# Token-row quadratic norms, their matrix made in the recurrent stage, and another order on VectorE

**Profiler page.** How to read it: one execution, slowest core, us unless ns; L and a number is a source line. 1 busy time by engine, 2 the same in 40 slices (tenths; PEclk the granted TensorE clock), 3 DMA queues, 4 the chain that set the end, 5 groups by cost and what they waited for, 6 DMA issues and landing times. The chain is left out here.

```text
span 509.2 us, 11468 instructions
## 1 busy us (share of the span) xinstructions
PE 317.1 (62%) x4185; PEld 219.5 (43%) x4185; DVE 316.5 (62%) x956; ACT 250.5 (49%) x559; POOL 139.4 (27%) x126
## 2 busy tenths in 40 slices
PE   4499799724137665668999958510066969699200
PEld 3264355312015434446777738410023747577200
DVE  0026579898988786763656640998853464534575
ACT  1123233200326687768999922847534545434264
POOL 1000627181444466530000000430020444431300
PEclk9569576656566798757999985965557988889855
DMA  4724610000010001111222224100000000000005
GB/s 107 146 59 124 138 41 1 3 1 1 0 24 24 24 24 26 44 36 28 70 73 67 73 74 93 43 0 1 1 0 0 1 0 1 1 1 0 0 21 145
DMA packets 34604, 19.30 MB, mean 38 GB/s; under 512 B 2976, under 2 KB 33728, under 8 KB 34560
## 3 DMA queue, kind: packets, MB, share of 16 engines
q1 hardware_dynamic: 34560, 18.71, 15.2%
HBM read 12.04 MB, written 6.65 MB: 37 GB/s over the span
## 5 line engine op out<-in xcount | busy, mean ns | idle before, releaser
L798 ACT ACTIVATE Pb<-ps 128x1024 f32<-128x1024 f32 x64 | 61.9, 1022 | 4.5 <-PE ps L1550 4.0
L726 ACT ACTIVATE hsT<-ps 128x32 f32<-128x32 f32 x128 | 25.2, 197 | 78.0 <-PE ps L1410 78.0
L1479 PE MATMUL ps<-ident,UP 128*128 128x128 f32 x64 | 13.7, 354 | 66.6 <-POOL UP L702 38.2
L1502 PE MATMUL ps<-wqkv_sb,uT 128*128 128x384 f32 x64 | 32.5, 649 | 22.4 <-ACT uT L740 22.4
L1410 PE MATMUL ps<-hsT,wh_sb 128*32 128x32 f32 x1016 | 40.5, 232 | 6.7 <-ACT hsT L726 4.7
L1479 PEld LDWEIGHTS ps<-ident,UP 128*128 128x128 f32 x64 | 9.6, 181 | 71.7 <-issue 47.0
L1410 PEld LDWEIGHTS ps<-hsT,wh_sb 128*32 128x32 f32 x1016 | 24.9, 127 | 36.1 <-ACT hsT L726 35.6
L679 POOL TENSOR_TENSOR QK<-QK,ada 128x512 f32 (+1 forms) x8 | 12.2, 1527 | 102.5 <-DVE QK L1217 102.5
L1563 PE MATMUL ps<-Pb,Vb 128*32 128x128 f32 x1024 | 36.1, 284 | 2.7 <-DMA Vb<-v_scratch 2.0
L1645 PEld LDWEIGHTS ps<-w_sb,Pb 128*128 128x128 f32 x256 | 33.6, 206 | 4.3 <-issue 4.3
L1115 DVE COPY x_st<-ps 128x512 f32<-128x512 f32 x32 | 22.1, 692 | 21.1 <-PE ps L1563 21.1
(11 more groups left out here) (254 smaller groups left out, 794.8 us busy)
## 6 DMA issues: line engine op xcount, KB each, us to landing
v_scratch<-Vaug SPq DMA_DIRECT2D x8, 288.0 KB, 3.2
Vb<-v_scratch SPq DMA_DIRECT2D x32, 72.0 KB, 1.9
x_st<-in_x_dram SPq DMA_DIRECT2D x32, 64.0 KB, 2.8
X<-in_x_dram SPq DMA_DIRECT2D x8, 256.0 KB, 4.5
o_scratch<-ob SPq DMA_DIRECT2D x32, 64.0 KB, 1.6
QK<-o_scratch SPq DMA_DIRECT2D x8, 256.0 KB, 4.1
out_dram<-X SPq DMA_DIRECT2D x8, 256.0 KB, 3.0
ada<-ada_scratch SPq DMA_DIRECT2D x4, 384.0 KB, 6.0
```

Source lines behind the costliest of these rows:

```text
L726: A.activation(hsT[par][:, s * N:(s + 1) * N], ps[:, par, s * N:(s + 1) * N], ACT.Tanh).then_inc(h_ready, 1)
L798: A.activation(Pb[par][:, 2 * hf:2 * hf + 2, :, :].rearrange("p g j q -> p (g j q)"), ps[:, bank:bank + 2, :].rearrange("p g c -> p (g c)" ...
L1479: ins = turn(ps[:, bank, k * P:(k + 1) * P], UP[par][:, k, :], ident[:, :])
L1502: mm(ps[:, 2 + k, 0:3 * D], uT[par][:, k * P:(k + 1) * P], wqkv_sb[:, :], start=True, stop=True).then_inc(qkv_ps, 1)
```

**Timings so far.**

| what | value |
|---|---|
| median of 3 runs | 509.44 us (509.05 to 511.7) |
| the profiled execution, its own time | 511.02 us |
| its span in the trace | 509.2 us |
| mean granted TensorE clock, share of full speed | 0.746 |
| TensorE matmul busy | 317.1 us (62%) |
| VectorE busy | 316.5 us (62%) |
| ScalarE busy | 250.5 us (49%) |
| GpSimd busy | 139.4 us (27%) |

**Computes.**

```python
def plin(x, w, b):
    return expmap0(logmap0(x) @ w + b)
...
# x: (32, 128, 128); D = 128, FF = 512
x = x + _L0_cond_ref(x, cond, Wx, Wh, b)          # a recurrent scan: h = tanh(h @ Wh + x_t @ Wx + b)
...
# the second layer: attention in a hyperbolic space, then
xn = layer_norm(logmap0(x))
xm = expmap0(xn * (1 + sc_mlp) + sh_mlp)
ff = plin(plin(xm, w_f1, b_f1), w_f2, b_f2)
ff_t = g_mlp * logmap0(ff)
return mobius_add(residual, expmap0(ff_t))
```

**Modification.** G and the two vectors with b_f1 are made by TensorE at the end of the recurrent stage: the transposes of w_f1 stand in the last recurrent group, the products follow behind it, and ScalarE does the copies that VectorE did. Before, they stood behind the attention. w_f1 b_f1 becomes a 129th column of the matrix (times 2), and the rows UP get a 129th column of ones, filled once at the start by GpSimd.

The norm is then formed by token rows: four products of 128 tokens with the 129 columns, and four VectorE instructions that multiply by the rows UP and accumulate along each row. In the diff the ScalarE and VectorE parts come first, then TensorE's. The products with ones go, and so does their wait. Three of the four results lie in bank 5, the fourth in bank 0, which the transposes use too, so the transposes wait for VectorE's instructions.

VectorE's order in a group changes: new_x ahead of the clip factor of the norm, and the output of a group ahead of the sums of the group behind it.

```diff
-        UP = [sb(f"UP{i}", [P, TILES, D]) for i in range(2)]
+        UP = [sb(f"UP{i}", [P, TILES, D + 1]) for i in range(2)]
...
+        def z_place(k):
+
+            return ps[:, 5, k * (D + 1):(k + 1) * (D + 1)] if k < TILES - 1 else ps[:, 0, 0:D + 1]
...
             for i in range(2):
+                G.memset(UP[i][:, :, :], 1.0).then_inc(up_ones, 1)
...
             def clip_u3(j, par):
 
                 pool.wait_ge(ru_ready3, j // 2 + 1)
-                pool.wait_ge(uT_ps3, nn(j - 1))
-                G.tensor_tensor(UP[par][:, :, :], tiles(cols(U3, j, GW)), per_tile(RU, j), ALU.mult).then_inc(up_ready3, 1)
+                pool.wait_ge(zu_done, nn(j - 1))
+                G.tensor_tensor(UP[par][:, :, 0:D], tiles(cols(U3, j, GW)), per_tile(RU, j), ALU.mult).then_inc(up_ready3, 1)
...
+            act.wait_ge(w1T_ps, 1)
+            A.activation(w1T[:, :, 0:D], ps[:, 5, :].rearrange("p (c d) -> p c d", c=CHUNKS), ACT.Copy).then_inc(w1T_copied, 1)
+            A.activation(w1T[:, :, D], b1[:, :], ACT.Copy).then_inc(w1T_copied, 1)
+            act.wait_ge(gram_ps, 1)
+            A.activation(W1G[:, 0:D], ps[:, 6, 0:D], ACT.Copy).then_inc(gram_copied, 1)
+            A.activation(W1G[:, D:D + 1], ps[:, 6, D:D + 1], ACT.Copy, scale=2.0).then_inc(gram_copied, 1)
+            A.activation(B1S[:, :], ps[:, 6, D + 1:D + 2], ACT.Copy).then_inc(gram_copied, 1)
...
-            dve.wait_ge(w1T_ps, 1)
-            V.tensor_copy(w1T, ps[:, 6, :]).then_inc(w1T_copied, 1)
-            dve.wait_ge(gram_ps, 1)
-            V.tensor_copy(W1G[:, :], ps[:, 7, 0:D]).then_inc(gram_copied, 1)
-            V.tensor_scalar(W1B[:, :], ps[:, 7, D:D + 1], 2.0, None, ALU.mult).then_inc(gram_copied, 1)
-            V.tensor_copy(B1S[:, :], ps[:, 7, D + 1:D + 2]).then_inc(gram_copied, 1)
...
             def quadratic(j, par):
 
                 dve.wait_ge(z_ps, j + 1)
-                dve.wait_ge(ss_ps, nn(j - 1))
-                V.scalar_tensor_tensor(ZU[par], ps[:, 5, :], W1B[:, 0:1], uT[par][:, :], ALU.add, ALU.mult).then_inc(zu_done, 1)
+                for k in range(TILES):
+                    ins = V.scalar_tensor_tensor(spent[par][:, k, :], z_place(k), 1.0, UP[par][:, k, :], ALU.mult, ALU.mult, accum_out=ACC[:, par, k:k + 1])
+                ins.then_inc(zu_done, 1)
...
             def clip_v(j):
 
                 dve.wait_ge(rv_sqrt, j)
-                dve.wait_ge(ss_ps, j + 1)
-                V.tensor_scalar(RV[:, 0, :], ps[:, 5, 0:TILES], B1S[:, 0:1], EPS2, ALU.add, ALU.max).then_inc(rv_max, 1)
+                dve.wait_ge(zu_done, j + 1)
+                V.tensor_scalar(RV[:, 0, :], ACC[:, j % 2, :], B1S[:, 0:1], EPS2, ALU.add, ALU.max).then_inc(rv_max, 1)
...
                 if j + 1 < GROUPS:
                     quadratic(j + 1, 1 - par)
                     clip_v(j + 1)
-                    factor_v(j + 1, 1 - par)
                 if j + SHIFTED < GROUPS:
                     new_x(j + SHIFTED)
+                if j + 1 < GROUPS:
+                    factor_v(j + 1, 1 - par)
+                second(j, par)
                 if j > 0:
                     sum2(j - 1, 1 - par)
-                second(j, par)
                 if j % 2 and j + SHIFTED < GROUPS:
                     clip_pair3((j + 3) // 2)
...
+            def w1_transpose(c):
+
+                if c == 0:
+                    pe.wait_ge(ada_used, 2)
+                ins = turn(ps[:, 5, c * P:(c + 1) * P], w1_sb[:, c * P:(c + 1) * P], ident[:, :])
+                if c == CHUNKS - 1:
+                    ins.then_inc(w1T_ps, 1)
+
+            def w1_products():
+
+                pe.wait_ge(w1T_copied, 2)
+                for c in range(CHUNKS):
+                    mm(ps[:, 6, 0:D + 1], w1T[:, c, 0:D], w1T[:, c, :], start=c == 0, stop=c == CHUNKS - 1, skip_group_check=True)
+                for c in range(CHUNKS):
+                    ins = mm(ps[:, 6, D + 1:D + 2], b1[:, c:c + 1].broadcast_to([P, P]), b1[:, c:c + 1], start=False, stop=c == CHUNKS - 1,
+                             skip_group_check=True)
+                ins.then_inc(gram_ps, 1)
...
             pe.wait_ge(x1_added, GROUPS)
+            pe.wait_ge(gram_copied, 3)
...
             pe.wait_ge(pv_ps, N)
             pe.wait_ge(o_norm, N)
-            for c in range(CHUNKS):
-                ins = turn(ps[:, 6, c * P:(c + 1) * P], w1_sb[:, c * P:(c + 1) * P], ident[:, :])
-            ins.then_inc(w1T_ps, 1)
             o_transposes(0, 0)
-            pe.wait_ge(w1T_copied, 1)
-            for c in range(CHUNKS):
-                chunk = w1T[:, c * D:(c + 1) * D]
-                mm(ps[:, 7, 0:D], chunk, chunk, start=c == 0, stop=c == CHUNKS - 1, skip_group_check=True)
-            for c in range(CHUNKS):
-                mm(ps[:, 7, D:D + 1], w1T[:, c * D:(c + 1) * D], b1[:, c:c + 1], start=False, stop=c == CHUNKS - 1, skip_group_check=True)
-            for c in range(CHUNKS):
-                ins = mm(ps[:, 7, D + 1:D + 2], b1[:, c:c + 1].broadcast_to([P, P]), b1[:, c:c + 1], start=False, stop=c == CHUNKS - 1, skip_group_check=True)
-            ins.then_inc(gram_ps, 1)
...
             def quadratic(j, par):
 
                 pe.wait_ge(uT_copied3, j + 1)
-                pe.wait_ge(rv_max, j)
-                mm(ps[:, 5, :], W1G[:, :], uT[par][:, :], start=True, stop=True).then_inc(z_ps, 1)
-
-            def squared_norms(j, par):
-
-                pe.wait_ge(zu_done, j + 1)
+                pe.wait_ge(zu_done, j)
                 for k in range(TILES):
-                    ins = mm(ps[:, 5, k:k + 1], ZU[par][:, k * P:(k + 1) * P], ones[:, :], start=True, stop=True)
-                ins.then_inc(ss_ps, 1)
+                    ins = mm(z_place(k), uT[par][:, k * P:(k + 1) * P], W1G[:, :], start=True, stop=True)
+                ins.then_inc(z_ps, 1)
...
                 if last < 2:
                     quadratic(j + 1, 1 - par)
                     for c in range(CHUNKS - 1):
                         f1(j + 1, 1 - par, c)
-                    squared_norms(j + 1, 1 - par)
                 f2(j, par, 0)
                 if last < 2:
                     f1(j + 1, 1 - par, CHUNKS - 1)
                 f2(j, par, 1)
                 if not last:
+                    pe.wait_ge(zu_done, j + 2)
                     u_transposes(j + 2, par, 0, up_ready3, uT_copied3, j + 2, uT_ps3)
                 for k in range(2, TILES):
                     f2(j, par, k)
```

More of the change, by code:

```diff
@@ L220, in build @@
         RV = sb("RV", [P, 6, TILES])
-        W1G, W1B, B1S = sb("W1G", [P, D]), sb("W1B", [P, 1]), sb("B1S", [P, 1])
-        w1T = SQT[:, :, :, :].rearrange("p a k d -> p (a k d)")[:, 0:FF]
-        ZU = [vsq[i][:, 0:GW] for i in range(2)]
+        W1G, B1S, ACC = sb("W1G", [P, D + 1]), sb("B1S", [P, 1]), sb("ACC", [P, 2, TILES])
+        flat = [Tq[i][:, :, :, :].rearrange("p a k d -> p (a k d)") for i in range(2)]
+        w1T = flat[1][:, 0:CHUNKS * (D + 1)].rearrange("p (c d) -> p c d", c=CHUNKS)
+        spent = [flat[i][:, 0:TILES * (D + 1)].rearrange("p (k d) -> p k d", k=TILES) for i in range(2)]
         S2 = SQT[:, :, :, :].rearrange("p a k d -> p (a k d)")[:, FF:FF + 32 * NT].rearrange("p (i n) -> p i n", n=NT)
@@ L321, in build @@
         zu_done = sem("zu_done")
-        ss_ps = sem("ss_ps")
+        up_ones = sem("up_ones")
         vT_copied = sem("vT_copied")
@@ L578, in _ @@
             for i in range(2):
+                G.memset(UP[i][:, :, :], 1.0).then_inc(up_ones, 1)
+            for i in range(2):
                 G.memset(Vb[i][:, :], 0.0).then_inc(pool_const, 1)
@@ L631, in clip_u @@
                 pool.wait_ge(uT_ps, nn(j - 1))
-                G.tensor_tensor(UP[par][:, :, :], tiles(cols(U1, j, GW)), per_tile(RU, j), ALU.mult).then_inc(up_ready, 1)
+                G.tensor_tensor(UP[par][:, :, 0:D], tiles(cols(U1, j, GW)), per_tile(RU, j), ALU.mult).then_inc(up_ready, 1)
             def scale_k(j, par):
@@ L1321, in hidden @@
                     clip_v(j + 1)
-                    factor_v(j + 1, 1 - par)
                 if j + SHIFTED < GROUPS:
                     new_x(j + SHIFTED)
+                if j + 1 < GROUPS:
+                    factor_v(j + 1, 1 - par)
+                second(j, par)
                 if j > 0:
                     sum2(j - 1, 1 - par)
-                second(j, par)
                 if j % 2 and j + SHIFTED < GROUPS:
                     clip_pair3((j + 3) // 2)
-            dve.wait_ge(gram_copied, 3)
+            dve.wait_ge(up_ones, 2)
             quadratic(0, 0)
@@ L1460, in group @@
                         ada_piece(ada_at[s])
+                    if last and s in x_at:
+                        w1_transpose(x_at[s])
             group(0, 0, 1)
@@ L1471, in _ @@
                 h_transpose(GROUPS - 1, 1, k)
+            w1_products()
             def u_transposes(j, par, bank, ready, copied, copies, done):
@@ L1478, in u_transposes @@
                 for k in range(TILES):
```

(5 more changed lines are left out.)

**Outcome.** The kernel now needs 4.5% less time.

The changed kernel takes 486.35 us (median; 484.78 to 489.68), against 509.25 us of the kernel before in the same comparison: a ratio of 0.9553 (95% interval 0.949 to 0.9616), 22.9 us less. The profiled execution took 487.23 us, its span is 485.4 us, against 509.2 us of before.

The account below looks back on a forecast made before the run. TensorE was taken to bound the smooth feed-forward groups, VectorE's late product to hold it behind clip pairs. Gains 5.0 + 6.6 + 7.5 + 2.8 = 21.9 us, less about 1, give 21 us: 488 us, between 482 and 496.

Parts of the forecast that it names:

- The matrix: Behind the attention: made in the recurrent stage, where TensorE has gaps, the matrix leaves 5.0 us to be taken away.
- The products with ones: Feed-forward smooth groups, bounded by TensorE: four norm products of 0.95 us a group go, about 6.6 us over seven groups.
- The groups behind a clip pair: Feed-forward stage, two pairs: VectorE's late product and the slower rest cost 15 us; half counted as gain, 7.5 us.
- The end: After the last feed-forward product: the last group's output, held by the sums of the group before, starts earlier; 2.8 us go.
- The deduction of 1 us: Taken off the summed gain: about 1 us for longer VectorE work and the extra fills at the start.
- The rival: Feed-forward transposes waiting for VectorE's norms stall every group; all seven take 17.0 us, time near 535 us; slower 0.03.

**Why the prediction was right, and where its terms were off.**

The main cause of the measured 22.9 us is that TensorE no longer waits for VectorE's norms ahead of the feed-forward products in the two groups behind a clip pair. From the first product of such a group to that of the next, the two took 17.02 and 15.92 us before and 12.78 and 9.81 after, 10.4 us less together; with that wait alone put back into the changed kernel they took 14.97 and 15.04 us and the kernel 492.26 us. VectorE's new order has a part in it (below). The matrix (5.4 us), the other groups of the stage (4.6 us in all, for the most part products no longer made) and the end of the stage (3.0 us) make up the rest. The prediction of 488 us (482 to 496) named these four places, and the time came out 1.65 us from it, partly by luck: two of its terms missed in opposite directions.

**The matrix: 5.0 us predicted, 5.4 measured.** The prediction read it as the gap between the copy of the first transposes behind the attention and the products that read it. From these transposes to the first ones of the feed-forward stage the time fell from 66.08 to 60.67 us, and with the matrix moved alone it fell to 60.76 us. The same work, at the end of the recurrent stage, delayed nothing: the first products of the projections start at 138.31 us against 138.48 before. Here the gap that TensorE's own work had made was given back in full.

**The products with ones: 6.6 us predicted, about 4.5 measured.** This is the term that was mis-sized. The prediction multiplied 0.95 us by seven groups, as if TensorE bounded each. With four such products put back in each of seven groups, which nobody waits for, the stage grew by 3.5 us and the kernel by 2.5. They cost 0.76 to 1.11 us in each of five groups, about 4.5 us together, and nothing in the two behind a clip pair: there they only use up TensorE's wait for VectorE (0.39 and 0.38 us instead of 1.05 and 1.28). The group after the first of these two became 0.77 us shorter all the same, because TensorE, busy all through it in both kernels, had a granted clock of 1.00 instead of 0.83. Removed work on an engine is worth its own time only in the groups where no other engine ends the wait.

**The groups behind a clip pair: 7.5 us predicted, half of 15, and 10.4 measured.** The 15 us counted both groups like the first one; the second's wait and slower rest add up to 6.6 us (4.10 and 2.5) instead of 7.6, so the two held 14.1. The mechanism was the one named: VectorE's product for the norms stands behind the clip factors in VectorE's order, TensorE waited 4.16 us for it, and then ran at the lower clock (a granted clock of 0.80 over that group, 1.00 after the change). After the change TensorE meets VectorE only ahead of the transposes, and waits 1.05 us there. The place of the wait explains most of it: put back where it was, without any product, it costs 3.35 and 3.59 us, and the granted clock in these steps falls from 1.00 to 0.77. Part of the 10.4 us is VectorE's new order: alone in the kernel before, it shortened the two steps by 2.4 and 1.3 us, since the output and the clip factors behind it no longer wait for sums whose squares ScalarE makes late. The prediction said that the sums leave the way, but gave them no term of their own here.

**The end: 2.8 us predicted, 3.0 measured.** The prediction had read the output of the last group as held by VectorE's sums of the group before. The output of the last group starts 0.04 us behind the last feed-forward product, and the end of the stage took 5.73 us instead of 8.69. The order alone did the same in the kernel before (5.74 us).

**The deduction of 1 us: not seen as named.** VectorE's four accumulating instructions take 0.93 us from the start of the first to the end of the last read, against 0.75 us of the one before. A cost of the fill with ones does not show: TensorE's first instruction starts at 4.51 us against 4.41, and in eight kernels, five of them with the fill, it starts between 4.35 and 4.70. What the change did cost lay elsewhere. VectorE now writes the next x right behind the norms, and there it falls beside GpSimd's gating products. In the group behind the first clip pair, gating starts 1.1 us behind the clip factors in both kernels; x started 4.0 us behind them before and starts 1.1 us behind them now. Its four instructions took up to 3.31 us instead of 1.14. ScalarE's copy waits behind that, and TensorE for the copy (2.94 us in that group). With the gating held until x was written, the stage was 3.6 us shorter and the kernel took 482.28 us; 2.0 of the 3.6 are this group, and 1.7 are the next one, in which the granted clock was 1.00 instead of 0.83. The prediction had no term for it.

**The rival, that TensorE's transposes, which now wait for VectorE's norms, would stall in every group, fell:** they waited in two groups, 2.3 us in all.

The sum was closer than its terms: 2.0 us too much for the other groups (6.6 predicted, 4.6 measured) and 2.9 us too little for the groups behind a clip pair largely cancelled.

What stays open: the shares of products and wait in the norms are read from putting each back alone (3.5 and 7.7 us in the stage, together 11.2, against 9.3 for the norms by rows without the new order), and were not both put back at once. The lengths inside the stage come from one profiled execution of each kernel, and the clock behind a wait is part of them.

**What to carry to other kernels.**

When an engine's program meets a result of another engine too early, move the meeting behind work that does not need it, and price it by the wait that goes and by the clock behind it, not by the instructions saved: here the wait put back cost the stage 7.7 us and the products 3.5. Count saved work only in the groups in which that engine ends the wait; find them in the trace, step by step. And when an engine's work moves earlier, ask what the other engines run at that time: here x fell beside GpSimd's gating, which slowed the very engine that had been freed.

**What the runs showed of the hardware.**

GpSimd's work can hold VectorE's up in on-chip memory. The timeline of the changed kernel shows x (L1260) written beside GpSimd's gating products (L699 and L703), two of the three times:

```profile
408.45 1.27 POOL L699 TENSOR_TENSOR QK<-QK,ada 128x512 f32<-128x512 f32 x1
408.46 3.28 DVE L1260 SCALAR_TENSOR_TENSOR X<-QK,BE,X 128x128 f32<-128x128 f32 x4
...
417.06 1.27 POOL L699 TENSOR_TENSOR QK<-QK,ada 128x512 f32<-128x512 f32 x1
...
418.27 2.14 DVE L1260 SCALAR_TENSOR_TENSOR X<-QK,BE,X 128x128 f32<-128x128 f32 x4
...
418.41 1.33 POOL L703 TENSOR_TENSOR QK<-QK,X 128x512 f32<-128x512 f32 x1
```

Four instructions of VectorE with two operands in that memory take 3.28 and 2.14 us instead of 1.14, a single one up to 1.437 us instead of 0.345; GpSimd's keep their 1.27 us, or nearly (1.33 where VectorE came first). With GpSimd held until x was written, no instruction of x took more than 0.345 us. The norms' instructions, which read one operand from the accumulators of TensorE, take their 0.29 us beside GpSimd as well (a median of 0.288 us over all 32):

```profile
407.45 1.04 POOL L709 TENSOR_TENSOR UP<-QK,RU 128x512 f32<-128x512 f32 x1 [4.12 <-DVE RU L1014]
407.49 0.08 DVE L1299 DVE_READ_ACCUMULATOR Tq<-ps,UP 128x1 f32 x1
407.49 0.29 DVE L1299 SCALAR_TENSOR_TENSOR Tq<-ps,UP 128x129 f32<-128x129 f32 x1
```

The Trainium skill states this in "SBUF — State Buffer", section "SBUF: two separate sides": VectorE's instructions with two SBUF inputs and a GpSimd instruction that reads SBUF share one pair of ports, whichever starts first holds it for the whole instruction, and the other is blocked. The trace agrees for VectorE: the longest instruction lost 1.09 us, less than one product of 1.27, and the instructions with a single SBUF input lost nothing. That VectorE blocks GpSimd in turn shows here as 0.06 us at most.

TensorE's clock (a step is the time from the first product of one group to that of the next): in the changed kernel the two steps behind a clip pair have a granted clock of 1.00 (the level of 2.4 GHz) in their windows, with waits of 1.05 and 1.28 us in them; the products behind a wait of 2.94 us at the end of the first one ran slower (1.85 us for the four first products, 1.06 in the step after), with a granted clock of 0.83 over that step. Behind a wait of 2.95 us at the same place, in the kernel with products put back that nobody waits for, they took 1.16 us and the granted clock was 1.00: the length of the wait alone did not decide. With waits of 3.35 and 3.59 us within the steps the granted clock of the windows was 0.77. There TensorE's busy time rose by 2.83 and 2.92 us (11.62 against 8.79, 11.45 against 8.53), for the same work: 5.8 of the 7.4 us by which the two steps grew are products at the lower clock, not the waits themselves.
